# Gate logits behind the first hidden products of the last network, and Silu's table loaded at the end of the attention

## The chip, the cores and the metric

The kernel runs on all eight cores of one Trainium2 chip, one program on each, each core with one of the eight sequences of the batch. The time is the device time in microseconds of the slowest core. Each core has a matrix engine (TensorE, PE in the rows), an engine for elementwise work and reductions (VectorE, DVE), one for activation functions (ScalarE, ACT), a general one (GpSimd, POOL) and a queue that issues transfers (SyncE, SP). The engines run their own instruction streams in the order in which they are written, and wait for one another by semaphores.

## The reference

Two layers of a gated network over 256 tokens of width 256 (one sequence a core). With LN the layer normalisation without weights:

```
x = x + tanh(g_xattn[0]) * attention0(LN(x), ctx, ctx, mask, ...)     # 16 heads, biases, mask
x = x + tanh(g_ffn[0])   * experts0(LN(x))                            # 8 experts choose 64 tokens each, SwiGLU
x = x + tanh(g_xattn[1]) * attention1(LN(x), ctx, ctx)                # 16 heads, causal
x = x + tanh(g_ffn[1])   * network1(LN(x))                            # below

def network1(fx):                                  # fx: 256 x 256
    shared_out = swiglu(fx @ w_shared_in) @ w_shared_out              # swiglu(a|b) = silu(a) * b
    probs = softmax(fx @ w_gate + gate_bias)                          # 8 experts
    top_val, top_idx = top_k(probs, 2)
    wdense = zeros.at[token, top_idx].add(top_val)
    hid = swiglu(fx @ w1_shared)                                      # one hidden layer for all experts
    return shared_out + sum over e of wdense[:, e:e+1] * (hid @ w2[e])
```

The change lies in the last line, `network1`.

## The kernel before, in words

The program is written by hand in one block for each engine; nothing plans the order of the work, so it is the order of the lines. A product in network1 is split in three to keep precision at the rate of a single pass: each operand has a high part (rounded by a ScalarE copy) and a low part (the rest, by a VectorE or GpSimd subtraction), and high·high, high·low and low·high are added up in one bank of the accumulators (PSUM, eight banks of 512 columns). The weights' parts are made during the second attention.

Behind the second attention TensorE runs fillers that multiply zeros (`keep_warm`, line 707), turns the normalised tokens into banks 0 and 1 (`turn_tokens`, line 714) and runs six more fillers. ScalarE makes the high parts of the turned tokens (line 457), VectorE the low parts (658), and ScalarE then copies the tokens in full precision (460) for the gate. TensorE makes the gate logits in bank 7 (line 1098) and then, waiting for high and low parts in full, the hidden layers: 24 products with `w1` into banks 4 and 5 (the parts for Silu and for the multiplication), 24 with the shared network's weights into banks 6 and 0 (`product`, line 1090, 256 columns each). Then come, for each half of the tokens, four groups of six products of 512 columns (two experts each) and one group of six of 256 columns (the shared network).

VectorE adds the bias to the gate logits and subtracts the maximum (661 to 663), ScalarE makes the exponential (462), and VectorE normalises it, finds the two largest and makes the gate weights `wd1` (667 to 679). ScalarE's Silu (465) needs another function table than the exponential, which is loaded ahead of it. VectorE multiplies Silu's result by the other part (683), ScalarE rounds the product to its high part (467), VectorE makes the low part (685); this once for each of the two hidden layers. At the end VectorE adds the output groups up, each expert times its gate weight (693, 698), and SyncE stores each half of the tokens.

Of the kernel before, what the change touches and what calls it, by code (L numbers as in the profile page):

```python
# [10 lines left out]
ALU = mybir.AluOpType  # L11
ACT = mybir.ActivationFunctionType
# [6 lines left out]
P = 128  # L19
CORES, S, D = 8, 256, 256  # L20
NH, W = 16, 16
TT = S // P
DT = D // P
# [6 lines left out]
H1 = 256  # L30
NE1 = 8
# [12 lines left out]
WARM_START, WARM, WARM_ROUND = 7, 3, 3  # L44
# [3 lines left out]
VM = 7  # L48
# [14 lines left out]
HIDDEN_BANKS = ((4, 5), (6, 0))  # L63
# [3 lines left out]
HI, LO = 0, 1  # L67
# [27 lines left out]
def build_program(nc, x, ctxT, ctx, keys1, mask, bqk, vector, gates, wq, wk, wv, gate_up, down,  # L95
                  ws_in, w1s, ws_out, w2, out):
    with ExitStack() as keep:
# [3 lines left out]
        def sb(name, shape, dt=F32, where=keep):  # L101
            return where.enter_context(nc.sbuf_tensor(name, shape, dt))
# [13 lines left out]
        gw0, gw1 = gw[:, 0, :, :], gw[:, 1, :, :]  # L116
# [13 lines left out]
        xn3, xn3T = xn, xnT  # L130
# [32 lines left out]
        lg1, e1 = sb("lg1", [P, TT, NE1]), sb("e1", [P, TT, NE1])  # L163
# [2 lines left out]
        best, find = sb("best", [P, TT, 8]), sb("find", [P, TT, 8])  # L166
        wd1 = sb("wd1", [P, TT, NE1])
        acc = xn2
        scratch = [sb(f"scratch{i}", [P, TT]) for i in range(2)]


        with ExitStack() as ring:
# [16 lines left out]
        def bank(i):  # L189
            return ps[:, i, :]  # L190
# [163 lines left out]
        def _(act):  # L354
# [13 lines left out]
            def exponentials(layer):  # L368

                a, width = A[layer], (2 * S, S + P)[layer]  # L370
                for m, n in enumerate(B_HEADS[layer]):
                    g, h = divmod(n, GH)
                    act.wait_ge(a["b_ps"], m + 1)
                    if g >= 2:
                        act.wait_ge(a["pv_ps"], g - 1)
                    elif layer and m == 0:
                        act.wait_ge(A[0]["pv_ps"], NG)
                        act.wait_ge(gatedT_ps, TT)
                    act.activation(probs[g % 2][:, h, 0:width], bank(B_BANKS[layer][m])[:, 0:width], ACT.Exp).then_inc(a["p_ok"], 1)  # L379
                    if m in VALUES_COPIED[layer]:  # L380
                        take_values(layer, VALUES_COPIED[layer].index(m))
                take_values(layer, NG - 1)
# [68 lines left out]
            for g in range(NG):  # L451
                take_q(1, g)
            exponentials(1)

            act.wait_ge(xnT_ps[3], 1)
            for d in range(DT):
                act.activation(xn3_p[HI][:, d, :], bank(d)[:, 0:S], ACT.Copy).then_inc(xn3_hi, 1)
            for d in range(DT):
                act.wait_ge(xn3_lo, d + 1)
                act.activation(xn3T[:, d, :], bank(d)[:, 0:S], ACT.Copy).then_inc(xnT_ok[3], 1)  # L460
            act.wait_ge(lg1_ok, 1)
            act.activation(e1[:], lg1[:], ACT.Exp).then_inc(e1_ok, 1)
            for i in range(2):
                act.wait_ge(f_ps, 2 * i + 1)
                act.activation(hid[i][:], bank(HIDDEN_BANKS[i][0]).rearrange("p (c s) -> p c s", c=2), ACT.Silu).then_inc(f_act, 1)
                act.wait_ge(hid_ok, i + 1)
                act.activation(hid_p[i][HI][:], hid[i][:], ACT.Copy).then_inc(hid_hi, 1)

# [2 lines left out]
        def _(dve):  # L471
# [184 lines left out]
            for d in range(DT):  # L656
                dve.wait_ge(xn3_hi, d + 1)
                dve.tensor_tensor(xn3_p[LO][:, d, :], bank(d)[:, 0:S], xn3_p[HI][:, d, :], ALU.subtract).then_inc(xn3_lo, 1)

            dve.wait_ge(lg1_ps, 1)  # L660
            chain.then(dve.tensor_tensor(lg1[:], bank(7)[:, 0:TT * NE1].rearrange("p (t e) -> p t e", t=TT), bcast(gb1[:], 1, TT), ALU.add))
            chain.then(dve.tensor_reduce(sm1[:], lg1[:], AX, ALU.max))
            dve.tensor_tensor(lg1[:], lg1[:], bcast(sm1[:], 2, NE1), ALU.subtract).then_inc(lg1_ok, 1)
            chain.add(dve.memset(top1[:, :, NE1:2 * NE1], -2.0))
            chain.add(dve.memset(find[:, :, 2:8], -2.0))
            dve.wait_ge(e1_ok, 1)
            chain.then(dve.tensor_reduce(sm1[:], e1[:], AX, ALU.add))
            chain.then(dve.reciprocal(sm1[:], sm1[:]))
# [8 lines left out]
            chain.then(dve.scalar_tensor_tensor(out=wd1[:], in0=top1r[:, :, 0:NE1], scalar=-1.0, in1=top1[:, :, 0:NE1],  # L677
                                                op0=ALU.is_lt, op1=ALU.mult))
            chain.then(dve.tensor_scalar(wd1[:], wd1[:], tg[:, 3:4], None, ALU.mult))
            for i in range(2):  # L680
                dve.wait_ge(f_act, i + 1)
                dve.wait_ge(f_ps, 2 * i + 2)
                dve.tensor_tensor(hid[i][:], hid[i][:], bank(HIDDEN_BANKS[i][1]).rearrange("p (c s) -> p c s", c=2), ALU.mult).then_inc(hid_ok, 1)
                dve.wait_ge(hid_hi, i + 1)
                dve.tensor_tensor(hid_p[i][LO][:], hid[i][:], hid_p[i][HI][:], ALU.subtract).then_inc(hid_lo, 1)

            for t in range(TT):
                for e in range(NE1):
# [14 lines left out]
        def _(pe):  # L703
            def keep_warm(n, b):

                for _ in range(n):
                    pe.matmul(bank(b).rearrange("p (a b) -> p a b", a=4), zerosb[:], bcast(zerosb[:], 1, 4), start=True, stop=True,  # L707
                              skip_group_check=True)
# [372 lines left out]
            warm_through_norm(1, 3)  # L1081
            pe.wait_ge(xn_ok[3], TT)
            turn_tokens(xn3, bank).then_inc(xnT_ps[3], 1)
            keep_warm(2 * WARM, VM)

            def product(dst, stationary, moving, inner):

                for k in range(inner):
                    for i, (a, b) in enumerate(PART_PRODUCTS):
                        last = pe.matmul(dst, stationary(a, k), moving(b, k), start=(k == 0 and i == 0),  # L1090
                                         stop=(k == inner - 1 and i == len(PART_PRODUCTS) - 1))
                return last


            pe.wait_ge(xnT_ok[3], DT)
            for t in range(TT):
                for d in range(DT):
                    last = pe.matmul(bank(7)[:, t * NE1:(t + 1) * NE1], xn3T[:, d, t * P:(t + 1) * P], gw1[:, d, :],
                                     start=(d == 0), stop=(d == DT - 1))
            last.then_inc(lg1_ps, 1)  # L1100

            pe.wait_ge(xn3_hi, DT)
            pe.wait_ge(xn3_lo, DT)
            pe.wait_ge(w_lo, len(PIECES))
            for i, w in enumerate((w1_p, wsi_p)):
                for k in range(2):
                    for c in range(2):
                        lo = k * H1 + c * P
                        last = product(bank(HIDDEN_BANKS[i][k])[:, c * S:(c + 1) * S],
                                       lambda a, d: w[a][:, d, lo:lo + P], lambda a, d: xn3_p[a][:, d, :], DT)  # L1110
                    last.then_inc(f_ps, 1)
            pe.wait_ge(hid_hi, 1)
            pe.wait_ge(hid_lo, 1)
            for t in range(TT):
                tokens = slice(t * P, (t + 1) * P)
                for q in range(4):
                    if t == 1 and q == 3:
                        pe.wait_ge(acc_ok, 2)
                    product(bank(OUT_BANKS[t][q]), lambda a, c: hid_p[0][a][:, c, tokens],
                            lambda a, c: w2_p[a][:, c, 2 * q:2 * q + 2, :].rearrange("p e d -> p (e d)"), 2).then_inc(out_ps, 1)  # L1120
                if t == 0:
                    pe.wait_ge(hid_hi, 2)
                    pe.wait_ge(hid_lo, 2)
                else:
                    pe.wait_ge(acc_ok, 4)
                product(bank(SHARED_OUT[t])[:, 0:D], lambda a, c: hid_p[1][a][:, c, tokens], lambda a, c: wso_p[a][:, c, :], 2)\
                    .then_inc(out_ps, 1)
# [57 lines left out]
```

## Time and profile before

| | us |
|---|---|
| three timed runs | 177.02, 177.3, 177.74; median 177.3 |
| profiled execution, its own time | 177.1 |
| its span (first to last instruction, slowest core, core 5) | 175.4 |
| TensorE busy in it | 158.0 (90%) |
| VectorE busy | 73.5 (42%) |
| ScalarE busy | 50.7 (29%) |
| GpSimd busy | 29.3 (17%) |

The span is what the trace shows of one execution; the time also holds what lies around it. Busy times are means over stages with different limits, so they don't say what a change in one stage is worth: that is read from the waits of the stage. A matmul row's length is modelled and overlaps the next one; the distance of two starts is what a product costs in a stream.

### The profile page before, as it was taken

The numbers are of one execution on the slowest core, as the hardware profiler recorded it, in microseconds if no ns is written. First come the engines' busy times: TensorE is split into PE (matmuls) and PEld (weight loads), VectorE is DVE, ScalarE is ACT, GpSimd is POOL, SyncE is SP. The second block draws the span as 40 slices with busy tenths as digits, with TensorE's granted clock in tenths as the row PEclk, the third lists the DMA queues.
The fourth block names the chain that finished last, engine by engine and source line by source line (L and its number), as shares of the span: only waits on it lengthen the run. The fifth ranks groups of instructions, "written<-read, shape, count | busy, mean of one in ns | idle before, by whom it ended". The sixth has DMA issues, their size and how long they took to land.

```text
span 175.4 us, 2775 instructions; the slowest of 8 cores (171.5 to 175.4 us)
## 1 busy us (share of the span) xinstructions
PE 158.0 (90%) x1097; PEld 89.8 (51%) x1097; DVE 73.5 (42%) x187; ACT 50.7 (29%) x103; POOL 29.3 (17%) x50
## 2 busy tenths in 40 slices
PE   7998989787688999999999999979999778999993
PEld 2485756452322444444444543635566542698882
DVE  5536466435389402111110110142754535366663
ACT  2302254360120015122022022597033550361000
POOL 4680000001000300000000000006999102000000
PEclk9999999999969999999999999999999999998888
DMA  6999999999700019998999999910000000000000
GB/s 136 284 292 314 265 391 338 323 346 316 299 0 0 4 52 235 346 321 278 336 344 329 318 377 316 351 53 6 0 0 4 0 4 0 0 0 6 0 30 30
DMA packets 4337, 30.88 MB, mean 176 GB/s; under 512 B 666, under 2 KB 932, under 8 KB 2148
## 3 DMA queue, kind: packets, MB, share of 16 engines
q1 hardware_dynamic: 4304, 30.69, 53.7%
q8 instruction: 9, 0.15, 0.4%
q14 instruction: 4, 0.03, 0.1%
q10 hardware_dynamic: 20, 0.01, 0.0%
HBM read 30.43 MB, written 0.26 MB: 175 GB/s over the span
## 4 chain that ended last, share of the span: by engine, by line
PE 74%; DVE 13%; ACT 5%; issue 3%; DMA 2%; POOL 1%; POOLq 0%; ACTq 0%; DVEq 0%
PE ps L986 15%; PE ps L1090 11%; PE ps L1010 8%; PE ps L721 7%; PE ps L848 3%; PE ps L707 3%; PE ps L728 3%; PE ps L997 3%; PE ps L816 3%; PE ps L1017 2%; ACT probs L379 2%; PE ps L963 2%; PE ps L859 2%; DVE top L607 2%; DMA bqk_s<-in_bqk 2%
## 5 line engine op out<-in xcount | busy, mean ns | idle before, releaser
L707 PE MATMUL ps<-zerosb 128*128 128x512 bf16 x92 | 28.0, 424 | 4.1 <-DVE zerosb L531 1.0
L986 PE MATMUL ps<-gu_s,qk 128*64 128x512 f32 x128 | 30.5, 600 | 0.0
L379 ACT ACTIVATE probs<-ps 128x512 f32<-128x512 f32 (+1 forms) x32 | 15.2, 547 | 20.4 <-PE ps L728 20.4
L631 DVE TENSOR_TENSOR probs<-probs,ps 128x512 f32<-128x512 f32 x8 | 5.5, 688 | 34.2 <-PE ps L986 32.7
L707 PEld LDWEIGHTS ps<-zerosb 128*128 128x128 bf16 x92 | 8.2, 104 | 18.6 <-issue 4.3
L294 POOL TENSOR_SCALAR rs<-mv 128x2 f32<-128x2 f32 x4 | 0.8, 191 | 100.5 <-DVE mv L478 100.5
L1010 PE MATMUL ps<-wd_s,probs 128*64 128x256 f32 x128 | 15.2, 381 | 0.0
L986 PEld LDWEIGHTS ps<-gu_s,qk 128*64 128x64 f32 x128 | 8.3, 136 | 12.4 <-issue 11.7
L429 ACT ACTIVATE probs<-ps 128x512 f32<-128x512 f32 x8 | 4.8, 599 | 32.0 <-PE ps L986 32.0
L349 POOL TENSOR_TENSOR w_lo<-w_s,w_hi 128x512 fp32r<-128x512 f32 x10 | 12.3, 1267 | 0.9 <-DVE q_nat L483 0.9
L1010 PEld LDWEIGHTS ps<-wd_s,probs 128*64 128x64 f32 x128 | 8.9, 137 | 6.7 <-issue 3.1
L493 DVE TENSOR_REDUCE minus_max<-ps 128x4 f32<-128x1024 f32 x8 | 9.7, 1223 | 4.6 <-PE ps L721 4.6
L721 PE MATMUL ps<-qk 32*128 32x256 f32 x64 | 7.9, 399 | 1.4 <-ACT qk L363 0.6
L728 PE MATMUL ps<-qk 32*128 32x256 f32 x64 | 7.7, 396 | 0.7 <-DVE qk L503 0.7
L693 DVE SCALAR_TENSOR_TENSOR xn<-ps,wd,xn 128x256 f32<-128x256 f32 x14 | 6.8, 484 | 3.1 <-PE ps L1090 2.8
L816 PE MATMUL ps<-probs,v_aug 128*32 128x256 f32 (+1 forms) x128 | 7.7, 358 | 0.4 <-DVE qk L503 0.4
L721 PEld LDWEIGHTS ps<-qk 32*128 32x128 f32 x64 | 5.0, 184 | 4.0 <-ACT qk L363 1.6
L1090 PE MATMUL ps<-w_hi,hid_lo 128*128 128x512 f32 x16 | 6.9, 431 | 0.0
L1090 PE MATMUL ps<-w_lo,hid_hi 128*128 128x512 f32 x16 | 6.9, 431 | 0.0
L1090 PE MATMUL ps<-w_hi,hid_hi 128*128 128x512 f32 x16 | 6.9, 430 | 0.0
L721 PE MATMUL ps<-k_t,qk 32*128 32x128 f32 (+1 forms) x64 | 6.5, 348 | 0.0
L997 PEld LDWEIGHTS ps<-ident,probs 128*128 128x128 f32 x32 | 3.4, 140 | 6.0 <-issue 4.9
(196 smaller groups left out, 243.0 us busy)
## 6 DMA issues: line engine op xcount, KB each, us to landing
gu_s<-in_gate_up SPq DMA_DIRECT2D x8, 2048.0 KB, 16.2
wd_s<-in_down SPq DMA_DIRECT2D x8, 1024.0 KB, 18.6
w_s<-in_w SPq DMA_DIRECT2D x1, 2048.0 KB, 13.3
wsi_s<-in_ws_in SPq DMA_DIRECT2D x1, 512.0 KB, 9.5
w_s<-in_w1s SPq DMA_DIRECT2D x1, 512.0 KB, 9.9
xs<-in_x SPq DMA_DIRECT2D x1, 256.0 KB, 3.3
wk_s<-in_wk SPq DMA_DIRECT2D x1, 256.0 KB, 3.2
ctxT_s<-in_ctxT SPq DMA_DIRECT2D x1, 256.0 KB, 5.0
```

The lines of the kernel that those rows point to most:

```text
L349: pool.tensor_tensor(part_of[LO], raw, part_of[HI], ALU.subtract).then_inc(w_lo, 1)
L379: act.activation(probs[g % 2][:, h, 0:width], bank(B_BANKS[layer][m])[:, 0:width], ACT.Exp).then_inc(a["p_ok"], 1)
L493: dve.tensor_reduce(m[:, :, h:h + 2, MAX_ROW], ps[:, b:b + 2, :].rearrange("p b (t k) -> p t b k", t=TT), AX, ALU.max, negate=True).then_i ...
L693: dve.scalar_tensor_tensor(out=acc[:, t, :], in0=bank(OUT_BANKS[t][e // 2])[:, e % 2 * D:(e % 2 + 1) * D], scalar=wd1[:, t, e:e + 1], in1= ...
L707: pe.matmul(bank(b).rearrange("p (a b) -> p a b", a=4), zerosb[:], bcast(zerosb[:], 1, 4), start=True, stop=True, skip_group_check=True)
L721: return pe.matmul(bank(n % GH)[:, k0:k1], q_t[j:j + HW, g, t * P:(t + 1) * P], k_t[layer][j:j + HW, g, 0:k1 - k0], start=(layer == 0), st ...
L728: return pe.matmul(bank(B_BANKS[layer][m])[:, t * S:t * S + S - lo], k_t[layer][j:j + HW, g, t * P:(t + 1) * P], q_t[j:j + HW, g, lo:S], s ...
L816: last = pe.matmul(bank(VM)[32 * hh:32 * hh + 32, lo:S], v_aug[layer][:, t, GH * g + hh, :], probs[g % 2][:, hh, t * S:t * S + S - lo], st ...
L986: last = pe.matmul(bank(banks[j % 2])[64 * e:64 * e + 64, :], xin[:, d, 2 * pair + e, :], gu_s[j % GU_SLOTS][:, w, e, d, :], start=(d == 0 ...
L997: last = pe.transpose(bank(HT[j % 2])[:, i * P:(i + 1) * P], h_s[:, j % 2, i * P:(i + 1) * P], ident[:])
L1010: last = pe.matmul(bank(DOWN)[64 * e:64 * e + 64, 0:D], hT_s[:, j % 2, i, 64 * e:64 * e + 64], wd_s[j % WD_SLOTS][:, e, i, :], start=(c == ...
L1090: last = pe.matmul(dst, stationary(a, k), moving(b, k), start=(k == 0 and i == 0), stop=(k == inner - 1 and i == len(PART_PRODUCTS) - 1))
```

## The change

TensorE no longer makes the gate logits ahead of the hidden products. It runs three fillers instead of six, and starts the 24 products of `w1` by the parts that are there first: high·high, then low weights with high tokens, then high weights with low tokens, each of the first six waiting for its own half of the tokens' parts. The gate logits come behind these 24 products, and then the 24 of the shared network. The fourth group of output products of the first half of the tokens, which uses the gate logits' bank, waits until VectorE has read them.

ScalarE loads Silu's table behind the attention's last copy, by an activation of a small scratch tile; the exponential of the gate stands between the second Silu and its high part, with a table load of its own. VectorE does the multiplication and low part of the first hidden layer ahead of the gate's logits, the multiplication of the second ahead of the gate weights and its low part behind them.

```
@@ scalar
             exponentials(1)
+            table(ACT.Silu, 2)
...
-            act.wait_ge(lg1_ok, 1)
-            act.activation(e1[:], lg1[:], ACT.Exp).then_inc(e1_ok, 1)
             for i in range(2):
                 act.wait_ge(f_ps, 2 * i + 1)
                 act.activation(hid[i][:], ..., ACT.Silu).then_inc(f_act, 1)
+                if i == 1:
+                    act.wait_ge(lg1_ok, 1)
+                    act.activation(e1[:], lg1[:], ACT.Exp).then_inc(e1_ok, 1)
@@ vector
+            multiply_hidden(0)
+            low_hidden(0)
             dve.wait_ge(lg1_ps, 1)
...
+            multiply_hidden(1)
             dve.wait_ge(e1_ok, 1)
...
+            low_hidden(1)
@@ tensor
-            keep_warm(2 * WARM, VM)
+            keep_warm(WARM, VM)
...
+            def hidden(i, k, w, parts, first):
+
+                for c in range(2):
+                    lo = k * H1 + c * P
+                    for n, (a, b) in enumerate(parts):
+                        for d in range(DT):
+                            if first and c == 0:
+                                pe.wait_ge(xn3_hi if b == HI else xn3_lo, d + 1)
+                            last = pe.matmul(bank(HIDDEN_BANKS[i][k])[:, c * S:(c + 1) * S], w[a][:, d, lo:lo + P], xn3_p[b][:, d, :],
+                                             start=(n == 0 and d == 0), stop=(n == len(parts) - 1 and d == DT - 1))
+                last.then_inc(f_ps, 1)
...
+            parts = ((HI, HI), (LO, HI), (HI, LO))
+            hidden(0, 0, w1_p, parts, True)
+            hidden(0, 1, w1_p, parts, False)
+            find_experts()
+            for k in range(2):
+                hidden(1, k, wsi_p, parts, False)
...
+                    elif q == 3:
+                        pe.wait_ge(lg1_ok, 1)
```

TensorE's order before, from the turning of the tokens on (`xn3_hi` and `xn3_lo` are the tokens' parts, `w1_hi` and `w1_lo` those of the first hidden weights, `gw` the gate's):

```order
L714 MATMUL ps<-ident,xn 128x128 [waits xn_ok3]
L714 MATMUL ps<-ident,xn 128x128 x3
L707 MATMUL ps<-zerosb 128x512 x6
L1098 MATMUL ps<-gw,xnT 128x8 [waits xnT_ok3]
L1098 MATMUL ps<-gw,xnT 128x8 x3
L1090 MATMUL ps<-xn3_hi,w1_hi 128x256 [waits w_lo,xn3_lo,xn3_hi]
L1090 MATMUL ps<-xn3_lo,w1_hi 128x256
```

The same place of TensorE with the change, and the place of the gate logits further on (`wsi` are the shared network's weights):

```order
L723 MATMUL ps<-ident,xn 128x128 x3
L716 MATMUL ps<-zerosb 128x512 x3
L1120 MATMUL ps<-xn3_hi,w1_hi 128x256 [waits xn3_hi,w_lo]
L1120 MATMUL ps<-xn3_hi,w1_hi 128x256 [waits xn3_hi]
L1120 MATMUL ps<-xn3_hi,w1_lo 128x256 [waits xn3_hi] x2
L1120 MATMUL ps<-xn3_lo,w1_hi 128x256 [waits xn3_lo] x2
...
L1120 MATMUL ps<-xn3_lo,w1_hi 128x256 x2
L1108 MATMUL ps<-gw,xnT 128x8 [waits xnT_ok3]
L1108 MATMUL ps<-gw,xnT 128x8 x3
L1120 MATMUL ps<-xn3_hi,wsi_hi 128x256 x2
```

The first products have moved ahead of the gate logits, and the wait for the full copies of the tokens (`xnT_ok3`) with the logits behind the 24 products of `w1`.

ScalarE's order with the change, from the attention's last copy to the end (`hid0` and `hid1` are the two hidden layers):

```order
L387 ACTIVATE o_t<-ps 128x256 [waits pv_ps_1]
L357 ACT_TABLE_LOAD
L357 ACTIVATE scratch2<-half 128x2
L458 ACTIVATE xn3_hi<-ps 128x256 [waits xnT_ps3]
L458 ACTIVATE xn3_hi<-ps 128x256
L461 ACTIVATE xnT<-ps 128x256 [waits xn3_lo] x2
L464 ACTIVATE hid0<-ps 128x512 [waits f_ps]
L469 ACTIVATE hid0_hi<-hid0 128x512 [waits hid_ok]
L464 ACTIVATE hid1<-ps 128x512 [waits f_ps]
L467 ACT_TABLE_LOAD
L467 ACTIVATE e1<-lg1 128x16 [waits lg1_ok]
L469 ACTIVATE hid1_hi<-hid1 128x512 [waits hid_ok]
```

Before, the exponential stood ahead of the first Silu and the one table load between the two; now there are two loads, and the exponential has moved behind the second Silu.

## Rows read from the trace of the kernel before

**Rows 1.** Table of cores: span and mean granted TensorE clock.

```profile
core 1: 174.5 us, clock 0.988
core 5: 175.4 us, clock 0.973
```

**Rows 2.** Chain of waits, core 5, from 149 us: start, us, what.

```profile
149.73 0.39 ACT xn_hi L457
...
150.15 0.44 DVE xn_lo L658
...
152.43 19.18 PE ps L1090 x102
```

**Rows 3.** Timeline, TensorE, core 5: start, us, what, in brackets idle before.

```profile
149.53 1.46 PE L707 MATMUL ps<-zerosb 128*128 128x512 bf16 x6
149.75 0.81 PE L707 MATMUL ps<-zerosb 128*128 128x512 bf16 x3
151.37 1.06 PE L1098 MATMUL ps<-gw,xnT 128*128 128x8 f32 x8 [0.39 <-ACT xnT L460]
152.29 0.36 PE L1090 MATMUL ps<-xn_hi,w_hi 128*128 128x256 f32 x1
...
158.12 0.40 PE L1090 MATMUL ps<-w_hi,hid_hi 128*128 128x512 f32 x1
...
164.32 0.30 PE L1090 MATMUL ps<-wso_hi,hid_hi 128*128 128x256 f32 x1
...
172.10 0.30 PE L1090 MATMUL ps<-wso_hi,hid_lo 128*128 128x256 f32 x1
```

**Rows 4.** Timeline, ScalarE, core 5.

```profile
149.73 0.66 ACT L457 ACTIVATE xn_hi<-ps 128x256 fp32r<-128x256 f32 x2 [4.96 <-PE ps L714]
150.61 0.71 ACT L460 ACTIVATE xnT<-ps 128x256 f32<-128x256 f32 x2 [0.22 <-DVE xn_lo L658]
153.09 0.22 ACT L462 ACTIVATE e<-lg 128x16 f32<-128x16 f32 x1 [1.77 <-DVE lg L663]
153.33 1.28 ACT L465 ACT_TABLE_LOAD   x1
154.62 0.60 ACT L465 ACTIVATE hid<-ps 128x512 f32<-128x512 f32 x1
```

**Rows 5.** Timeline, VectorE, core 5.

```profile
150.15 0.76 DVE L658 TENSOR_TENSOR xn_lo<-ps,xn_hi 128x256 fp32r<-128x256 f32 x2 [1.17 <-ACT xn_hi L457]
...
153.34 0.17 DVE L667 TENSOR_REDUCE sm<-e 128x2 f32<-128x16 f32 x1 [0.24 <-ACT e L462]
...
155.54 0.69 DVE L683 TENSOR_TENSOR hid<-hid,ps 128x512 f32<-128x512 f32 x1 [0.25 <-PE ps L1090]
156.93 0.69 DVE L685 TENSOR_TENSOR hid_lo<-hid,hid_hi 128x512 fp32r<-128x512 f32 x1 [0.70 <-ACT hid_hi L467]
...
160.39 0.48 DVE L693 SCALAR_TENSOR_TENSOR xn<-ps,wd,xs 128x256 f32<-128x256 f32 x1
160.90 1.59 DVE L693 SCALAR_TENSOR_TENSOR xn<-ps,wd,xn 128x256 f32<-128x256 f32 x3
...
166.91 0.48 DVE L693 SCALAR_TENSOR_TENSOR xn<-ps,wd,xs 128x256 f32<-128x256 f32 x1 [0.79 <-PE ps L1090]
```

**Rows 6.** Stages, core 5: stretch, length, busy PE, PEld, DVE, ACT, POOL, clock, DMA.

```profile
152.29:158.12 5.83, 5.83 (x50) 5.83 (x50) 3.66 (x19) 3.32 (x5) 0.00 (x0) 1.00 0.00 0
158.82:172.40 13.58, 13.58 (x58) 11.39 (x56) 8.85 (x19) 0.63 (x1) 0.00 (x0) 0.81 0.03 10
```

**Rows 7.** Timeline, TensorE, core 1: first and last output product.

```profile
158.93 0.40 PE L1090 MATMUL ps<-w_hi,hid_hi 128*128 128x512 f32 x1
...
171.17 0.28 PE L1090 MATMUL ps<-wso_hi,hid_lo 128*128 128x256 f32 x1
```

**Rows 8.** Stages, TensorE, core 7: stretch, length, busy, clock, DMA.

```profile
core 7: us, PE busy (x), PEclk, DMA share, GB/s
...
168.00:171.00 3.00, 3.00 (x17) 1.00 0.00 0
```

More of the change, by code:

```diff
@@ L168, in build_program @@
         acc = xn2
-        scratch = [sb(f"scratch{i}", [P, TT]) for i in range(2)]
+        scratch = [sb(f"scratch{i}", [P, TT]) for i in range(3)]
         with ExitStack() as ring:
@@ L658, in _, with multiply_hidden, low_hidden @@
                 dve.tensor_tensor(xn3_p[LO][:, d, :], bank(d)[:, 0:S], xn3_p[HI][:, d, :], ALU.subtract).then_inc(xn3_lo, 1)
+            def multiply_hidden(i):
+                dve.wait_ge(f_act, i + 1)
+                dve.wait_ge(f_ps, 2 * i + 2)
+                dve.tensor_tensor(hid[i][:], hid[i][:], bank(HIDDEN_BANKS[i][1]).rearrange("p (c s) -> p c s", c=2), ALU.mult).then_inc(hid_ok, 1)
+            def low_hidden(i):
+                dve.wait_ge(hid_hi, i + 1)
+                dve.tensor_tensor(hid_p[i][LO][:], hid[i][:], hid_p[i][HI][:], ALU.subtract).then_inc(hid_lo, 1)
+            multiply_hidden(0)
+            low_hidden(0)
             dve.wait_ge(lg1_ps, 1)
@@ L679, in _ @@
             chain.then(dve.tensor_scalar(wd1[:], wd1[:], tg[:, 3:4], None, ALU.mult))
[L680 to L685, printed above, removed]
+            low_hidden(1)
             for t in range(TT):
@@ L1092, in product, with find_experts @@
                 return last
[L1095 to L1103, printed above, removed]
-            pe.wait_ge(w_lo, len(PIECES))
[L1105 to L1111, printed above, removed]
+            def find_experts():
+                pe.wait_ge(xnT_ok[3], DT)
+                for t in range(TT):
+                    for d in range(DT):
+                        last = pe.matmul(bank(7)[:, t * NE1:(t + 1) * NE1], xn3T[:, d, t * P:(t + 1) * P], gw1[:, d, :],
+                                         start=(d == 0), stop=(d == DT - 1))
+                last.then_inc(lg1_ps, 1)
+            def hidden(i, k, w, parts, first):
+                for c in range(2):
+                    lo = k * H1 + c * P
+                    for n, (a, b) in enumerate(parts):
+                        for d in range(DT):
+                            if first and c == 0:
[3 more added lines that the diff above has]
+                last.then_inc(f_ps, 1)
+            pe.wait_ge(w_lo, len(PIECES))
+            parts = ((HI, HI), (LO, HI), (HI, LO))
[4 more added lines that the diff above has]
+                hidden(1, k, wsi_p, parts, False)
             pe.wait_ge(hid_hi, 1)
```

## The prediction

> **What bounds the kernel now.** I read the table of cores first: core 5 is the slowest with 175.4 us, and its mean granted clock lies below that of core 1 [rows 1]. The chain of waits of core 5 then shows what ends the program: one run of TensorE products of line 1090, which starts at 152.43 us behind the gate logits and lasts 19.18 us; behind it stand only the last accumulations of VectorE and the store [rows 2]. Ahead of that run the chain hops for two microseconds from one small step to the next: ScalarE makes the tokens' high parts, VectorE the low parts, ScalarE copies the tokens once more in full, TensorE makes the gate logits. So time is won wherever TensorE's first product starts earlier, if nothing behind it becomes late. TensorE's own rows give the times: fillers from 149.53, gate logits from 151.37, first product at 152.29, first output product (512 columns) at 158.12 [rows 3].
>
> **The change part by part.** Times are those of core 5 in the profiled execution, whose time was 177.1 us with a span of 175.4 us, so 1.7 us lie around the span. The median of the three timed runs is 177.3 us, 0.2 us more; I take differences from the profile and add them to the median.
>
> *The first products begin with the high parts.* The two ScalarE copies of the high parts start at 149.73; the first ends near 150.12, the second at 149.73 + 0.66 = 150.39 [rows 2, 4]. Three of six fillers go; the starts of the first two lie 0.22 us apart (149.53, 149.75), so TensorE is free near 150.18 [rows 3]. The first product can start at about 150.20 instead of 152.29. The order is now high·high for both halves of the inner dimension, then low weights·high tokens, then high weights·low tokens. The second product needs the second high part: 150.39 plus about 0.05 us of signalling (ScalarE's full copies end at 150.61 + 0.71 = 151.32, TensorE starts at 151.37 [rows 3, 4]), so 150.44. At 0.1215 us a product (5.83 us for the 48 of the stage [rows 6]) the fifth stands at 150.80, where its low part is there (VectorE ends it near 150.59 [rows 2]); the sixth would stand at 150.92 and needs the second low part, 150.15 + 0.76 = 150.91 [rows 5], plus 0.05. So the seventh starts at 151.08 instead of 150.93: a stall of 0.15 us. Bounds: no stall, if the steps happen to fit, and 0.3 us, if each of the waits costs its signal anew.
>
> *The gate logits move behind 24 of the 48 products.* They aren't saved, only moved: from 151.37 to 152.29, 0.92 us for eight passes [rows 3]. Within a stream of products the first load of weights could hide, which takes one pass of 0.12 us off: 0.80 us. On the other side stands the length of the whole row, 1.06 us [rows 3]. I take 0.92, the measured distance.
>
> *The sum.* 150.20 + 0.15 + 5.83 (48 products) + 0.92 = 157.10 us for the first output product, against 158.12: 1.02 us earlier. From there on TensorE has the same products in the same order, and the tail behind the last of them is unchanged. That holds if four followers aren't late:
>
> *First hidden half.* Its second part ends near 153.5 (24 products from 150.35, the last with a length of at most the 0.36 us of the row at 152.29 [rows 3]). From VectorE's multiplication to the end of the low part the old rows take 2.08 us (155.54 to 156.93 + 0.69) [rows 5], so the pair is ready at 155.6, 1.5 us before the output products want it. TensorE doesn't wait.
>
> *Silu's table.* Its load of 1.28 us stood between the exponential and Silu at 153.33 [rows 4]. Now it stands behind the attention's last copy, in the 4.96 us in which ScalarE waited for the turned tokens [rows 4]. That alone gains nothing: VectorE began the first multiplication at 155.54, after 0.25 us of waiting for TensorE [rows 5], while Silu had ended at 154.62 + 0.60 = 155.22 [rows 4]. It becomes useful only because the products are earlier. Were the cover gone, the 1.28 us would still lie within the 1.5 us of spare time above.
>
> *Exponential and gate weights.* A table load (1.28 us) and the exponential (0.22) now stand behind the second Silu [durations: rows 4]. The second pair of products starts at 154.2 (150.35 + 2.92 + 0.92), so Silu of the second half starts near 155.9 and ends at 156.5; the load ends at 157.8, the exponential at 158.0. VectorE's multiplication of the second half waits for its products until 157.35 and ends at 158.05. Its chain from the sums to the gate weights took 1.95 us (153.34 to 155.29, where the pause of 0.25 us begins [rows 5]): it ends at 160.0, and the second low part, which now stands behind it, at 160.7. TensorE asks for that part at the first product of the shared network, 6.20 us after the output products began (164.32 − 158.12 [rows 3]), so at 163.3. Spare: 2.6 us. Bank 7, where the gate logits lie, is wanted by the fourth group of output products, behind 18 products of 0.26 us (13.98 us, 158.12 to 172.10 [rows 3], for 48 of 512 columns and 12 of 256), at 161.8; VectorE has read it at about 156.5, behind the first low part. The added wait costs nothing.
>
> *Accumulations.* They start at about 160.7 instead of 160.39 [rows 5], although TensorE is 1.0 us earlier. Nine at 0.52 us (160.39, 160.90 [rows 5]) end near 165.4. The second half's first output came at 166.91, after 0.79 us in which VectorE was idle [rows 5]; now it comes at 165.9, after 0.5 us. The bound at the end stays TensorE.
>
> So I forecast 175.4 − 1.0 = 174.4 us of span, 176.1 us for a profiled execution, **176.3 us** for a median. With the ends of the open terms (first start 150.18 to 150.30, stall 0 to 0.3, logits 0.80 to 1.06) the gain lies between 0.63 and 1.3 us.
>
> **The clock.** On core 5 the granted clock is 1.00 during the 48 products and 0.81 from the fourth output product to the end [rows 6]. Core 7 still has 1.00 close to its end [rows 8]. The output stage lasts 13.98 us on core 5 and 12.24 us on core 1 (158.93 to 171.17) [rows 3, 7]: the lower clock costs 1.74 us, more than the change brings. The forecast leaves the fall where it is in the work. The Trainium skill (TensorE: Matmul & The Clock Gate, section "Seeing it yourself") speaks of a current limit that takes a whole die to 13/16 of the clock once three of its cores run dense products, and holds it under the load. The level agrees with the 0.81 of core 5; that a whole die falls doesn't, as core 7 of the same die stays at 1.00 [rows 6, 8]. That rule speaks against a change that closes gaps; what it would do stands in the second and third of the cases that follow.
>
> **The rivals.** *Costlier steps:* the logits cost 1.06 us in the stream, the waits 0.3 and the first product starts at 150.30; 1.02 − 0.14 − 0.15 − 0.10 = 0.63 us remain: 176.7 us. For it: the row of the logits has that length, and each wait in the old chain shows some signalling. Against it: it takes three upper bounds together.
>
> *The lower clock reaches the late cores:* core 1 starts its output products 0.8 us after core 5 and ends earlier only by its clock. At 0.81 it would end at 174.5 + 1.74 − 1.02 = 175.2 us of span: 177.1 us, no change. For it: the stretch ahead is denser by the two microseconds of small steps. Against it: core 1 and core 7 kept their clock under the same products.
>
> *Slower:* the clock falls already at the first product, and on these late cores too. The 48 products then cost 5.83 × (1/0.81 − 1) = 1.37 us more: 176.6 us of span, **178.5 us**. It takes the late cores' fall, and it makes the kernel slower from the point at which that fall comes some 4 us (of the 5.83) ahead of the output products. Against it: on core 5 all 48 products ran at 1.00 [rows 6].
>
> *No fall at all:* then cores like 1 (174.5 us) set the end, 173.5 us of span: 175.4 us. The order of the work gives no reason for it; executions may differ in it.
>
> *The change doesn't shorten the path:* the gate weights come so late behind table and exponential that TensorE waits for the second low part. That costs nothing until they are 2.6 us late; at 3.6 us the whole gain is gone: 177.3 us. For it: two table loads now instead of one behind the attention. Against it: the first of them lies in idle time.
>
> **How the numbers follow.** A measurement of this kernel can tell from no change what exceeds about 0.5%, here 0.89 us, so faster means under 176.41 us and the forecast is just beyond. Forecast 0.60, with a range of its own of 176.1 to 176.5 us, a sixth of it within 0.5%; costlier steps 0.15; late cores 0.10; no fall 0.08; slower 0.05; no shortening 0.02. Faster: 0.50 + 0.08 = 0.58. Within 0.5%: 0.10 + 0.15 + 0.10 + 0.02 = 0.37. Slower: 0.05. The range of 175.4 to 177.2 us holds all but the slower case, the last one and the tails.
>
> **What would show it.** Right: the first product 0.5 us after ScalarE's first high part starts, the logits' row between two streams of 24 products, the first output product 7.4 us after that ScalarE start instead of 8.4, no idle time of TensorE ahead of it or of the shared products, the table load behind the attention's last copy. Wrong: TensorE idle before the output products, the second low part after the shared products' turn, VectorE without idle time up to the end, or a clock under 1.00 within the 48 products.

## The result, and the profile after

The changed kernel takes 175.27 us in the median where the kernel before took 177.38 us: ratio 0.988, with an interval of 0.983 to 0.993. The forecast was 176.3 us, in a range of 175.4 to 177.2: the direction was right, the size about half of what was measured, and the time lies 0.13 us below the range. Times here leave out executions in which neighbouring pairs of cores (0 and 1, 2 and 3, and so on) were granted a mean clock of 0.81 to 0.94, which take 189 us and more.

The profile after shows two things at once. This is its page and its table of cores:

```profile
span 173.5 us, 2772 instructions; the slowest of 8 cores (171.5 to 173.5 us)
PE 156.4 (90%) x1094; PEld 88.8 (51%) x1094; DVE 73.2 (42%) x187; ACT 52.2 (30%) x105; POOL 29.3 (17%) x50
PEclk9999999999987999999999999999999999999999
...
core 0: 173.5 us, clock 0.990
core 4: 172.7 us, clock 0.989
core 5: 173.3 us, clock 0.989
```

Before, core 5 ended last with a clock of 0.973 [rows 1]. Now no core has a low clock in its output stage; the slowest one (core 0) is at full clock there. Its two stages, by the columns of [rows 6]:

```profile
151.13:157.97 6.84, 6.84 (x58) 6.82 (x58) 2.50 (x9) 3.30 (x7) 0.00 (x0) 1.00 0.00 0
157.97:170.49 12.52, 12.52 (x62) 10.40 (x60) 10.77 (x31) 1.50 (x3) 0.00 (x0) 1.00 0.04 12
```

The output stage of core 5 stood at 0.81 before [rows 6]. From the first output product to the start of the last one it takes 12.24 us now (157.97 to 170.21), as on core 1 before [rows 7], and not 13.98.

The other thing is the path itself. TensorE, core 0 (columns as in [rows 3]):

```profile
151.13 0.57 PE L1120 MATMUL ps<-xn_hi,w_hi 128*128 128x256 f32 x2
151.54 0.40 PE L1120 MATMUL ps<-xn_hi,w_lo 128*128 128x256 f32 x2
151.78 0.44 PE L1120 MATMUL ps<-xn_lo,w_hi 128*128 128x256 f32 x2
152.06 0.40 PE L1120 MATMUL ps<-xn_hi,w_hi 128*128 128x256 f32 x2
...
154.21 0.95 PE L1108 MATMUL ps<-gw,xnT 128*128 128x8 f32 x8
155.02 0.48 PE L1120 MATMUL ps<-xn_hi,wsi_hi 128*128 128x256 f32 x2
...
157.97 0.40 PE L1099 MATMUL ps<-w_hi,hid_hi 128*128 128x512 f32 x1
...
163.43 0.28 PE L1099 MATMUL ps<-wso_hi,hid_hi 128*128 128x256 f32 x1
...
170.21 0.28 PE L1099 MATMUL ps<-wso_hi,hid_lo 128*128 128x256 f32 x1
```

ScalarE, core 0 (before: [rows 4]):

```profile
145.26 0.38 ACT L387 ACTIVATE o_t<-ps 128x256 f32<-128x256 f32 x1 [1.01 <-PE ps L825]
145.66 1.28 ACT L357 ACT_TABLE_LOAD   x1
146.96 0.20 ACT L357 ACTIVATE scratch<-half 128x2 f32<-128x2 f32 x1
150.61 0.66 ACT L458 ACTIVATE xn_hi<-ps 128x256 fp32r<-128x256 f32 x2 [3.45 <-PE ps L723]
152.97 0.60 ACT L464 ACTIVATE hid<-ps 128x512 f32<-128x512 f32 x1 [0.78 <-PE ps L1120]
157.34 1.28 ACT L467 ACT_TABLE_LOAD   x1
158.64 0.22 ACT L467 ACTIVATE e<-lg 128x16 f32<-128x16 f32 x1
```

The first high part starts at 150.61, the first output product at 157.97: 7.36 us. On every core of this profile it is 7.35 or 7.36 us; before it was 8.38 to 8.40 on each of the eight (core 5: 158.12 − 149.73 = 8.39 [rows 3, 4]). So the path is 1.03 us shorter; the sum had said 1.02. This distance, taken core by core, is the finest measure in this study: over the changed kernel's three profiles it lies between 7.34 and 7.38 us on every core, while the time of a kernel spreads by half a microsecond and more.

VectorE, core 0 (before: [rows 5]):

```profile
154.48 0.69 DVE L665 TENSOR_TENSOR hid<-hid,ps 128x512 f32<-128x512 f32 x1 [2.70 <-PE ps L1120]
155.87 0.69 DVE L669 TENSOR_TENSOR hid_lo<-hid,hid_hi 128x512 fp32r<-128x512 f32 x1 [0.70 <-ACT hid_hi L469]
...
160.87 0.69 DVE L669 TENSOR_TENSOR hid_lo<-hid,hid_hi 128x512 fp32r<-128x512 f32 x1
161.48 0.48 DVE L702 SCALAR_TENSOR_TENSOR xn<-ps,wd,xs 128x256 f32<-128x256 f32 x1
162.00 3.81 DVE L702 SCALAR_TENSOR_TENSOR xn<-ps,wd,xn 128x256 f32<-128x256 f32 x7
...
166.31 0.47 DVE L702 SCALAR_TENSOR_TENSOR xn<-ps,wd,xs 128x256 f32<-128x256 f32 x1
166.82 2.70 DVE L702 SCALAR_TENSOR_TENSOR xn<-ps,wd,xn 128x256 f32<-128x256 f32 x5
169.81 1.00 DVE L702 SCALAR_TENSOR_TENSOR xn<-ps,wd,xn 128x256 f32<-128x256 f32 x2 [0.29 <-PE ps L1099]
```

### The profile page after: what moved, and what is told of

It is laid out like the page before. It is cut to its first block, busy times and chain, and to the rows that moved or that the text cites. A ratio compares the mean times of both kernels' runs of the same rounds, so it can differ in the third digit from the quotient of the medians.

```text
span 173.5 us, 2772 instructions; the slowest of 8 cores (171.5 to 173.5 us)
## 1 busy us (share of the span) xinstructions
PE 156.4 (90%) x1094; PEld 88.8 (51%) x1094; DVE 73.2 (42%) x187; ACT 52.2 (30%) x105; POOL 29.3 (17%) x50
## 4 chain that ended last, share of the span: by engine, by line
PE 75%; DVE 13%; ACT 4%; issue 3%; DMA 2%; POOL 1%; ACTq 1%; POOLq 0%; DVEq 0%
PE ps L995 16%; PE ps L1019 8%; PE ps L730 7%; PE ps L1099 7%; PE ps L1120 4%; PE ps L716 3%; PE ps L857 3%; PE ps L737 3%; PE ps L1006 3%; PE ps L825 3%; PE ps L1026 2%; PE ps L868 2%; ACT probs L379 2%; PE ps L972 2%; DVE top L609 2%
## 5 line engine op out<-in xcount | busy, mean ns | idle before, releaser
L716 PE MATMUL ps<-zerosb 128*128 128x512 bf16 x89 | 27.4, 429 | 4.1 <-DVE zerosb L533 1.0
L349 POOL TENSOR_TENSOR w_lo<-w_s,w_hi 128x512 fp32r<-128x512 f32 x10 | 12.3, 1265 | 0.9 <-DVE q_nat L485 0.9
L505 DVE TENSOR_TENSOR qk<-qk,ps 128x256 f32<-128x256 f32 x8 | 3.4, 419 | 7.4 <-PE ps L804 7.4
L1099 PE MATMUL ps<-w_hi,hid_hi 128*128 128x512 f32 x16 | 6.3, 391 | 0.0
L1099 PE MATMUL ps<-w_lo,hid_hi 128*128 128x512 f32 x16 | 6.3, 391 | 0.0
```

The lines of the kernel that those rows point to most:

```text
L349: pool.tensor_tensor(part_of[LO], raw, part_of[HI], ALU.subtract).then_inc(w_lo, 1)
```

## Experiments

All but the first result come from three later sessions on two chips; kernels of one session share the runs of the kernel before (176.49 us for e1 to e4, 176.32 for e5 to e8, 176.47 for e9 to e12). "Path" is the distance from ScalarE's first high part to the first output product, in the profiled execution, the same on all eight cores within 0.05 us.

### Is it the change or the execution that the clock follows?

The 1.03 us of the path leave 1.1 us of the measured 2.1 us. Theory A: the fall of the clock in the output stage came with the executions of the kernel before, and the change has nothing to do with it. Theory B: the change keeps the clock up. Both kernels ran again, unchanged.

> The changed kernel once more, for the granted clock of every core in every execution. Both theories: the first output product comes 7.4 us after ScalarE's first high part starts (8.4 before). Theory A (the fall of the clock in the last stage belongs to the execution, not to the change): some executions show a core whose clock falls in the last stage, and these take 175.27 + up to 1.1, about 176.3 us; the others 175.3 us. Theory B (the change itself keeps the clock up, since the dense stretch begins and ends otherwise): no execution shows a fall in the last stage alone, all undisturbed ones 175.2 to 175.4 us.

> The kernel before once more, for the same question. Without a fall its slowest core would end at 174.5 us of span, 176.2 us of time (cores 1, 2 and 7 of its trace). Theory A: some executions are without a fall and take 176.2 to 176.4 us, so the ratio of after to before is 0.994 to 0.995 between executions of a like clock. Theory B: each execution has at least one core whose clock falls in the last stage, 177.0 us or more.

Measured: the changed kernel 175.27 us (six executions, 175.18 to 175.57), ratio 0.993, interval 0.991 to 0.995. The kernel before 176.49 us over 30 executions that served as comparison, and 176.44 us (176.04 to 177.1) over 11 more. In the 30 one core with a clock of 0.968 or 0.969 is the slowest or the next in four, which took 176.8 to 177.4 us; in the 11 there is none. Theory B as it was put, a fall in each execution of the kernel before and 177.0 us or more, is refuted. The slowest cores of the two profiled executions, of the changed kernel and of the kernel before, both at full clock:

```profile
core 1: 173.5 us, clock 0.990
...
core 2: 174.5 us, clock 0.990
```

They are 1.0 us apart, as their times are (175.20 and 176.24). So the kernel before mostly runs without the fall, and then the change is worth 1.0 to 1.2 us: theory A holds for most of the difference between the two sessions.

The profile's fall met two neighbouring cores together:

```profile
core 4: 174.9 us, clock 0.963
...
core 7: 174.5 us, clock 0.987
```

Cores 4 and 5 took 13.94 and 13.97 us from the first output product to the start of the last, the other six 12.24. Of the 69 executions of the kernel before that the later sessions compare, none shows a pair of cores with means like these. The four low cores named above are single ones. Where in the execution their clock was low isn't on record, so they can't be counted as this fall: a stretch at half clock of the kind seen in e5 below takes 0.01 off a core's mean (core 1 there, with one in its whole span, has 0.990, core 6 with two 0.980), and three of them would give 0.97 as well. Two of the eleven executions of e4, which has the changed order, show such a single core too (0.970).

What isn't settled is whether the change keeps the clock up where the kernel before loses it: in the executions compared later neither lost it on a pair of cores. Nor can it be told why the first session's executions of the kernel before all took 177.0 us or more, as only four of the 69 did later: only the profiled one has its clocks on record.

### The logits back in front

```
-            keep_warm(WARM, VM)
+            keep_warm(2 * WARM, VM)
...
+            find_experts()
             hidden(0, 0, w1_p, parts, True)
             hidden(0, 1, w1_p, parts, False)
-            find_experts()
```

> The changed kernel with one part undone on TensorE: six fillers and the gate logits stand ahead of all 48 hidden products again; ScalarE and VectorE keep the new order. Path: the first output product comes 8.4 us after the first high part starts, 1.0 us later than in the changed kernel. If the path alone decides (theory A) it takes 175.27 + 1.0 = 176.3 us where no clock falls. Theory B: it has the dense stretch of the kernel before, so the clock falls in it and it takes 177.0 to 177.4 us.

Measured: 176.54 us (176.26 to 177.01), ratio 1.000 with an interval of 0.999 to 1.001; path 8.46 us. All that the change brings goes back with this move on TensorE, although ScalarE and VectorE keep the new order and the first products still wait for each part by itself. The output stage of all eight cores stays at 12.24 us, where theory B wanted a fall; but the kernel before had none in the profile of e2 either, so that says little about the change.

### All parts before the first product

```
             pe.wait_ge(w_lo, len(PIECES))
+            pe.wait_ge(xn3_hi, DT)
+            pe.wait_ge(xn3_lo, DT)
```

> The changed kernel, but the first product waits for all high and low parts, as before; the gate logits stay behind 24 products. The second low part ends 0.76 us after VectorE's first starts, so the first product comes at 1.23 us after the first high part's start instead of 0.52, without the stall of about 0.15 us behind it. Theory of the prediction: 0.55 us later than the changed kernel, 175.8 us. Rival (it is the moved logits alone that count, the early start is eaten by the waits on each part): under 0.2 us, 175.3 to 175.5 us.

Measured: 176.09 us (175.67 to 176.49), ratio 0.998 (0.996 to 0.999); path 8.13 us, 0.77 more than the changed kernel. So of the 1.03 us some three quarters go with the start by the high parts, and a quarter comes from the moved logits by themselves. The two don't simply add: with the logits in front (e3) the start by the parts brings nothing. It is more than I expected, since TensorE wakes later than I had taken. Its timeline, core 6 (ScalarE's first high part starts at 150.69):

```profile
151.11 0.76 DVE L660 TENSOR_TENSOR xn_lo<-ps,xn_hi 128x256 fp32r<-128x256 f32 x2 [1.16 <-ACT xn_hi L458]
152.12 0.48 PE L1120 MATMUL ps<-xn_hi,w_hi 128*128 128x256 f32 x2 [0.82 <-DVE xn_lo L660]
```

The second low part ends at 151.87 and the product starts at 152.12, 0.25 us later; from ScalarE I had read 0.05 us [rows 3, 4] and used it for VectorE too.

### TensorE's part alone

TensorE as in the changed kernel, the blocks of ScalarE and VectorE as before:

```
-            table(ACT.Silu, 2)
...
+            act.wait_ge(lg1_ok, 1)
+            act.activation(e1[:], lg1[:], ACT.Exp).then_inc(e1_ok, 1)
             for i in range(2):
...
```

> TensorE's order as in the changed kernel, ScalarE's and VectorE's as before: the exponential ahead of the first Silu, Silu's table loaded between the two, all of the gate's work of VectorE ahead of the first multiplication. If TensorE's early start is all that counts: 175.3 us. If the order on the other two engines is needed for it: the gate logits start 3.6 us after the first high part (1.64 before), and the old rows put the end of the first low part 6.0 us behind the start of the logits, so the first output product comes 9.65 us after the first high part, against 7.36: 2.3 us more than the changed kernel, 177.5 us, slower than before by 1.1 us, with TensorE idle for over 2 us ahead of the output products.

Measured: 179.48 us (177.56 to 179.83), ratio 1.015 (1.010 to 1.020); path 9.66 us, 0.01 from what was expected. But only one of four executions has the expected time. The stages of TensorE, core 6, show why (stretch, length, busy, clock, DMA):

```profile
158.00:159.00 1.00, 0.20 (x2) 1.00 0.00 0
...
162.00:163.00 1.00, 1.00 (x4) 0.50 0.00 0
163.00:164.00 1.00, 1.00 (x4) 0.53 0.00 0
164.00:165.00 1.00, 1.00 (x6) 1.00 0.07 16
```

and its timeline:

```profile
160.35 0.60 PE L1090 MATMUL ps<-w_hi,hid_hi 128*128 128x512 f32 x1 [2.15 <-DVE hid_lo L685]
160.75 0.63 PE L1090 MATMUL ps<-w_lo,hid_hi 128*128 128x512 f32 x1
161.18 0.63 PE L1090 MATMUL ps<-w_hi,hid_lo 128*128 128x512 f32 x1
```

Behind 2.15 us without a product the granted clock is at its lower level, 1.2 GHz, for some 3 us; the products stand 0.43 us apart and the output stage takes 13.9 us. Cores 0, 3 and 6 show that, the other five (12.3 us) don't, though they were idle as long. That was a guess from one profile until the next kernel filled the gap:

```
+            keep_warm(9, 3)
             pe.wait_ge(hid_hi, 1)
             pe.wait_ge(hid_lo, 1)
```

> TensorE's order as in the changed kernel with the old order on ScalarE and VectorE, and nine fillers of zeros in the 2.15 us in which TensorE stood idle ahead of the output products. First output product at 9.66 us, as without them. If the idle stretch is what halved the granted clock on some cores there: no stretch at 0.50, output stage 12.3 us on all cores, 177.5 us. If the halving belongs to the execution: some cores with 13.9 us, 179 us.

Measured: 177.81 us (two executions, on the other chip, 177.74 and 177.89), ratio 1.008 (1.004 to 1.012); path 9.66 us, output stage 12.30 to 12.34 us on all eight cores. Core 5, timeline and stage:

```profile
158.17 2.12 PE L707 MATMUL ps<-zerosb 128*128 128x512 bf16 x9
160.47 0.47 PE L1090 MATMUL ps<-w_hi,hid_hi 128*128 128x512 f32 x1 [0.19 <-DVE hid_lo L685]
...
161.00:163.00 2.00, 2.00 (x10) 1.00 0.00 0
```

So the half clock there needs the idle stretch, though not every core falls behind one: in the 13 other profiles, e10's among them, none of the 104 cores is at half clock between the first output product and the last. The Trainium skill (TensorE: Matmul & The Clock Gate, section "What's actually happening") says that the low clock is the default and activity lifts it, which agrees with the 0.50 behind the gap and the 1.00 with fillers in it. And TensorE's new order alone makes the kernel slower than before, by 1.3 us even at full clock: it needs the new order on ScalarE and VectorE.

### Silu's table without its early load

```
             exponentials(1)
-            table(ACT.Silu, 2)
```

> The changed kernel without the early load of Silu's table, so the load stands right ahead of the first Silu: from 1.6 to 2.9 us after the first high part's start, Silu to 3.5. VectorE's first multiplication waits for the second 12 products until 3.9 us anyway. Theory of the prediction (the table is covered either way): no change, 175.2 to 175.5 us, first output product at 7.36 us. Rival (the early table is what lets the first Silu keep up): 0.3 us or more later, 175.6 to 176.5 us.

Measured: 175.30 us (175.20 to 175.56), ratio 0.994 (0.993 to 0.996); path 7.35 us. The load stands on ScalarE's way and nobody waits for it. ScalarE and VectorE of core 7:

```profile
152.29 1.28 ACT L463 ACT_TABLE_LOAD   x1
153.59 0.60 ACT L463 ACTIVATE hid<-ps 128x512 f32<-128x512 f32 x1
...
154.55 0.69 DVE L664 TENSOR_TENSOR hid<-hid,ps 128x512 f32<-128x512 f32 x1 [2.69 <-PE ps L1119]
```

Silu ends at 154.19, and VectorE waits for TensorE until 154.55. The part of the change that names Silu's table is worth nothing.

### One more operation ahead of the accumulations

```
             low_hidden(1)
+            dve.tensor_tensor(o_t[:, 0:2, :], hid[0][:], hid[0][:], ALU.add)
```

> The changed kernel with one more VectorE operation of 0.69 us ahead of the accumulations (a sum of two copies of a tile into a place that nothing reads). If TensorE bounds the end with half a microsecond to spare, as predicted: no change, 175.3 us. If VectorE's idle time of 0.29 us ahead of the last group is all the spare there is at full clock: 0.3 to 0.4 us later, 175.6 us.

Measured: 176.07 us (175.62 to 176.49), ratio 0.997 (0.995 to 0.999); path 7.36 us. VectorE of core 2 in the second half of the tokens:

```profile
166.94 0.47 DVE L703 SCALAR_TENSOR_TENSOR xn<-ps,wd,xs 128x256 f32<-128x256 f32 x1
167.44 3.81 DVE L703 SCALAR_TENSOR_TENSOR xn<-ps,wd,xn 128x256 f32<-128x256 f32 x7
171.36 0.48 DVE L708 SCALAR_TENSOR_TENSOR xn<-ps,tg,xn 128x256 f32<-128x256 f32 x1
```

No pause is left: VectorE bounds the end, and the span runs on 3.7 to 3.9 us behind the start of the last product instead of 3.3 to 3.4. The accumulations begin 0.60 us later behind the first high part than in the changed kernel, and the end comes 0.4 us later: some 0.2 of the 0.29 us of pause were spare at full clock.

### Further steps at both ends

The first products ordered so that eight need only high parts, with one filler instead of three; then, with that, the shared network's group ahead of a split last group. In these two kernels a hidden output isn't whole: both of its column halves are begun in turn in one bank. The kernel e9 begins halves in two banks instead, and there it is whole. The products are as many and of the same shapes either way, so the times can be read.

```
-            hidden(0, 0, w1_p, parts, True)
+            for b, d, ws in ((HI, 0, (HI, LO)), (HI, 1, (HI, LO)), (LO, 0, (HI,)), (LO, 1, (HI,))):
+                pe.wait_ge(xn3_hi if b == HI else xn3_lo, d + 1)
+                for w in ws:
+                    for c in range(2):
+                        last = pe.matmul(bank(HIDDEN_BANKS[0][0])[:, c * S:(c + 1) * S], ...)
```

> The changed kernel with one filler instead of three ahead of the products, and the first twelve products ordered by what is there: eight that need only high parts (first half of the inner dimension, then second), then four with the low parts. If the first start (0.52 us after the high part's) is set by the fillers and the stall of 0.13 us by the waits, the first product comes at 0.44 us and the first output product at 7.16 us: 175.1 us, 0.2 us less. If the start is set by ScalarE's copy and the signal alone, only the stall goes: 7.23 us, 175.15 us.

Measured: 175.33 us (175.14 to 175.65), ratio 0.995 (0.993 to 0.996); path 7.23 us and first product at 0.53 us on all cores. The start is set by ScalarE's copy and the signal, not by the fillers; the stall of 0.13 us goes. In the time it can't be seen.

```
+                    if t == 1 and q == 3:
+                        shared()
+                        for e, b, n in ((6, 3, 2), (7, 1, 6)):
+                            pe.wait_ge(acc_ok, n)
+                            product(bank(b)[:, 0:D], ..., 2).then_inc(out_ps, 1)
```

> The kernel with the denser start, and a shorter end: for the second half of the tokens the shared network's group comes ahead of the last experts' group, and that group is split into two of 256 columns, so that VectorE has one accumulation (0.5 us) instead of a late pair and one behind the last product. TensorE pays 0.08 us for the split. If VectorE's tail decides: the last accumulation ends 0.35 us earlier still, 174.7 us. If VectorE is late by then by its own load (it has only 0.29 us of idle time in the changed kernel's second half): no gain over the denser start, 175.1 us.

Measured: 175.72 us (175.48 to 176.19), ratio 0.997 (0.996 to 0.998): worse. VectorE of core 0, in the first half of the tokens already:

```profile
161.77 0.48 DVE L708 SCALAR_TENSOR_TENSOR xn<-ps,wd,xs 128x256 f32<-128x256 f32 x1
162.35 4.01 DVE L708 SCALAR_TENSOR_TENSOR xn<-ps,wd,xn 128x256 f32<-128x256 f32 x7
```

The seven took 3.81 us in the changed kernel. In my code each accumulation waited for its output and for the one before; in the changed kernel only every second one waits for an output. The next kernel waits only where a new output is due, and uses two banks for the start:

```
+                    if n == 0 or ready > steps[n - 1][0]:
+                        dve.wait_ge(out_ps, ready)
```

> A version meant to beat both: the first products interleave the first column halves of the two w1 outputs, which lie in two banks, so that eight products need only high parts and the stall of 0.13 us goes; and the end with the shared group ahead of a split last group, VectorE waiting for an output only where a new one is due. Start: first output product at 7.23 us after the first high part's start (7.36 in the changed kernel). End: if the second satisfied wait on each accumulation cost 0.05 us in the kernel with the split tail, VectorE is back at its old pace and ends 0.3 us earlier: together 174.8 us. If the split itself was what made it late: 175.5 us or more.

Measured: 175.17 us (four executions, 175.04 to 175.22), ratio 0.992 (0.989 to 0.995); path 7.23 us. VectorE of core 5 is back at its pace:

```profile
161.51 0.48 DVE L709 SCALAR_TENSOR_TENSOR xn<-ps,wd,xs 128x256 f32<-128x256 f32 x1
162.02 3.81 DVE L709 SCALAR_TENSOR_TENSOR xn<-ps,wd,xn 128x256 f32<-128x256 f32 x7
```

The span ends 3.1 to 3.2 us behind the start of the last product; with the 0.08 us that the split costs TensorE, some 0.1 us are won there instead of the 0.3 I expected. Beside it ran the changed kernel once more:

> The changed kernel a third time, beside the others on one chip. Both theories of the clock expect the first output product at 7.36 us. If the spread of the kernel before (slowest cores between 174.2 and 175.2 us at full clock) belongs to the executions and not to the order, the changed kernel shows some at 175.6 us and above too; if it is narrower in itself, all of its undisturbed executions lie between 175.2 and 175.6 us.

Measured: four executions of 175.46 to 175.79 us, one of 176.89 and one of 177.38; ratio 0.998 with an interval of 0.994 to 1.003, which the last two decide. In both a single core at a clock of 0.990 ends 1.3 and 2.2 us behind the next one. The kernel before shows the same in its slowest execution (178.19 us: core 7, at 0.989, 2.0 us behind the next). So the late cores at full clock belong to executions of either kernel; what makes them late isn't in a profile, and stays open. The kernel with both ends changed lies 0.3 us under the four on the same chip; its intervals against the kernel before overlap, so that it beats the changed kernel is likely, not shown.

## Why the prediction was wrong

**The step that failed** is the sentence "The forecast leaves the fall where it is in the work". I took differences from one execution in which core 5 was last because of its clock, and carried the 1.74 us of the lower clock over into the forecast as if they were part of the kernel. In the executions compared first the changed kernel had no such fall, so that the slowest cores were those that had been at full clock before: 174.5 us then, 173.5 now. That is the rival "no fall at all", priced at 175.4 us, measured at 175.27, to which I gave 0.08 because "the order of the work gives no reason for it". The order gives none, as the same kernel shows in e2 with 12.24 us on all eight cores; but an execution without the fall is no rarity, since none of the 69 later ones compared shows a pair of cores as low as that. The stages of the profile before held the hint: six of its eight cores had kept their clock, two of them in the prediction's own rows [rows 7, 8]. Against the kernel before in such executions (176.49 us) the changed one is 1.2 us faster, ratio 0.993, which is near the forecast's 1.0. In the first session the fall is shown for the profiled execution alone, where it puts core 5 0.9 us behind core 1; that it also made the timed ones long isn't shown, and late cores at full clock (e12) are another possible cause.

**The sum**, 1.02 us, was measured as 1.03, by two errors that cancel. The first product starts 0.52 us behind the first high part instead of 0.47, and the seventh at 1.45 us (152.06 − 150.61) instead of 1.35, since ScalarE's first signal to TensorE takes 0.14 us (150.99 to 151.13) and not 0.05, and the waits behind it cost another 0.05. The logits take 0.81 us in the stream (154.21 to 155.02) instead of 0.92, near the lower bound: their first load hides.

**The first hidden half** is ready at 156.56, 1.4 us ahead of the output products (1.5 in the text). **Silu's table** is covered, and not needed, as the text said (e6). **The exponential's** chain ends with the second low part at 161.56, 10.95 us behind the first high part, in the text 10.97. The spare there is 1.9 us and not 2.6, as TensorE asks at 163.43: my 6.20 us to the shared product came from core 5 at its lower clock.

**The accumulations** missed for the same reason. The text has VectorE idle for 0.5 us at the second half's first output; at full clock it has no pause there (166.31 right behind the one before) and 0.29 us ahead of the last group. "The bound at the end stays TensorE" holds, but with only some 0.2 us to spare (e11).

**The rivals.** Costlier steps: each of the waits was a little dearer, the logits cheaper, nothing remained. The late cores' fall and the slower case didn't come: no output stage of the changed kernel's profiles is longer than 12.25 us. The late gate weights: no.

The current limit that the Trainium skill describes (TensorE: Matmul & The Clock Gate, section "Seeing it yourself") was a reason to fear denser work. The denser kernel showed no fall in the executions compared here. Where the page has a whole die fall, the profile before decides otherwise for a fall so late in the program: cores 4 and 5 were at 0.81 while cores 6 and 7 of the same die kept 1.00 under the same products.

## What to carry to other kernels

Before a difference is added to a profiled execution, look at the clock of every core: where the slowest one is slowest by its clock, forecast from the slowest core at full clock, and hold the fall as a case of its own with the odds of many executions, not of one. Measure a change in the trace by the distance of two events on each core; here it repeats to 0.05 us, where the times of one kernel spread by half a microsecond and more. A consumer that is moved earlier pays only with the whole chain that feeds the next one: TensorE's new order alone cost 1.3 us, and the idle stretch that it opened cost up to two more by the clock.

## What the runs showed of the hardware

- In one execution the granted clock was 0.81 through the output stage on cores 4 and 5 alone, 1.7 us lost on each; the other six kept 1.00 under the same products (the profile before).
- After 2.15 us without a product, three of eight cores were granted 0.50 of the clock for some 3 us, 1.6 us lost on each; fillers in the gap kept all eight at 1.00 (e5, e10).
- A second wait that is already satisfied costs VectorE time: seven accumulations took 4.01 us with two waits each, 3.81 us where only some have two (e8, e9).
- VectorE's signal reached a waiting TensorE 0.25 us behind the end of its row, ScalarE's 0.05 us before and 0.14 us after (e4; [rows 3, 4]; the first product at 151.13 behind a copy that ends near 150.99).
- A table load took 1.28 us and the next activation started 1.30 us behind its start, 145.66 to 146.96; the activation ahead of it had ended 0.02 us before the load. The Trainium skill (ScalarE: Activation LUTs, section "What ACT_TABLE_LOAD costs") adds a drain of about 1.4 us; no such time shows here.
